# Redistributing the ternary weight blocks over the attention half, and a later matmul for the weight means

### What is the reference?

```python
scores = einsum('bld,sd->bls', inputs, key_param_tokens)
g = gelu(scores, approximate=False)
w = g / norm(g, axis=-1) * sqrt(S)
x = layernorm(x + einsum('bls,sv->blv', w, value_param_tokens))
# FFN: bit_linear(x, w1), depthwise conv over 3 rows, silu, bit_linear(h, w2)
def weight_quant(w):
    scale = 1.0 / clip(mean(abs(w)), 1e-05)
    return clip(round(w * scale), -1, 1) / scale
x = layernorm(x + ffn(x))
```

### Which lines change?

The two reductions over the sums of the weights are split off from `mean_finalize` and stay where they were. The matmul and what follows it come three handed-out steps later. Once the sums are done, the fourth value tile (the call that stands behind the third tile's steps) is followed by four ternary blocks instead of eight. Beside the scores, three of four steps hand out a block; before, every odd step and every eighth did. In the last block what is left is still handed out after the scores, ahead of `load_ffn`.

```diff
-    def mean_finalize():
+    def sums_total():
         O("vector", lambda v: v.reduce_sum(wtot[:, 0:1], wsum[:, 0:nU1], axis=AX.X),
           W(*sums_ok), "ve")
         O("vector", lambda v: v.reduce_sum(wtot[:, 1:2], wsum[:, nU1:nU1 + nU2], axis=AX.X),
           W(*sums_ok), "ve")
+        wst["tot_ok"] = sc.cur("ve")
+
+    def mean_finalize():
         O("tensor", lambda t: t.matmul(pC[:, 8:10], ones_sq[:], wtot[:],
                                        start=True, stop=True),
-          W(sc.cur("ve"), consts_ok, last["pC"]), "pe")
+          W(wst["tot_ok"], consts_ok, last["pC"]), "pe")
...
     means = list(range(nU))
     terns = list(range(nU, 2 * nU))
+    pause = []
 
     def wstep(n, on_act=False):
         for _ in range(n):
             if means:
                 mean_unit(means.pop(0), on_act)
                 if not means:
+                    sums_total()
+                    pause[:] = [None] * 3
+            elif pause:
+                pause.pop()
+                if not pause:
                     mean_finalize()
             elif terns:
                 tern_unit(terns.pop(0))
...
             if later:
                 later.pop(0)()
-            elif i > 0 and (means or ss % 2 or ss % 8 == 0 or i == nA - 1):
+            elif i > 0 and (means or ss % 4 != 2 or i == nA - 1):
                 wstep(1)
...
             if tt == nT - 1 and i + 1 < nA:
-                wstep(8, True)
+                wstep(8 if means else 4, True)
                 later += steps
                 continue
```

### Where does the old version spend its time?

The page is one execution under the profiler, slowest core; times in us unless marked ns, Lnnn a source line. Parts: engine busy times, 40 slices in busy tenths (PEclk is TensorE's granted clock), DMA queues, the critical chain, the costliest instruction groups (busy, mean ns, idle before and its releaser), DMA issues.

```text
span 2045.3 us, 28196 instructions; the slowest of 8 cores (2038.8 to 2045.3 us)
## 1 busy us (share of the span) xinstructions
PE 1869.1 (91%) x8836; PEld 842.4 (41%) x8836; DVE 1344.4 (66%) x1966; ACT 1059.6 (52%) x1431; POOL 618.4 (30%) x628
## 2 busy tenths in 40 slices
PE   6999999989998989899965898998989989899898
PEld 2444444434444444444522343443434434344343
DVE  2237474655667575784596787777867778777692
ACT  4326363531605134061553857848577585766851
POOL 4001101001010010101351744717357273562720
PEclk9999999998999999999987999999999999999999
DMA  9974747454445454557010011011110111101012
GB/s 139 172 184 132 218 134 221 128 156 125 132 137 147 126 158 110 177 137 222 6 41 32 21 42 62 22 41 42 49 55 21 42 42 59 45 21 49 34 42 83
DMA packets 108100, 194.87 MB, mean 95 GB/s; under 512 B 20912, under 2 KB 49584, under 8 KB 106928
## 3 DMA queue, kind: packets, MB, share of 16 engines
q1 hardware_dynamic: 90416, 125.95, 20.6%
q0 software_dynamic: 17536, 67.12, 13.7%
HBM read 167.87 MB, written 50.33 MB: 107 GB/s over the span
## 4 chain that ended last, share of the span: by engine, by line
PE 48%; DVE 17%; issue 11%; ACT 9%; another core or an unknown queue 6%; POOL 5%; DMA 3%; DVEq 1%; POOLq 0%; ACTq 0%; SPq 0%
PE pA L486 16%; PE pB L874 16%; PE pA L802 10%; PE pB L653 4%; DVE Z L735 3%; ACT X L679 3%; DVE X L701 2%; POOL R L712 2%; POOL R L716 2%; ACT R L730 2%; DVE X L663 2%; ACT Z L691 2%; ACT R L686 2%; DMA w2T_sc<-X 1%
## 5 line engine op out<-in xcount | busy, mean ns | idle before, releaser
L653 PE MATMUL pB<-xT_sb,R 128*128 128x512 bf16 x2048 | 492.7, 390 | 73.7 <-DVE X L663 72.5
L874 PE MATMUL pB<-xT_sb,R 128*128 128x512 bf16 x2048 | 458.2, 385 | 44.7 <-ACT R L882 25.6
L802 PE MATMUL pA<-R 128*128 128x512 fp8e4 x2048 | 474.6, 381 | 4.7 <-ACT R L791 4.7
L486 PE MATMUL pA<-R 128*128 128x512 bf16 x1984 | 444.4, 381 | 1.3 <-DVE Z L401 0.8
L712 POOL TENSOR_TENSOR R<-X,R 128x512 f32<-128x512 f32 x240 | 312.5, 1303 | 334.6 <-DVE X L701 304.7
L653 PEld LDWEIGHTS pB<-xT_sb,R 128*128 128x128 fp8e4 x2048 | 199.9, 100 | 341.3 <-issue 127.6
L882 ACT ACTIVATE R<-pB 128x512 bf16<-128x512 f32 x256 | 152.6, 596 | 335.2 <-PE pB L874 334.8
L874 PEld LDWEIGHTS pB<-xT_sb,R 128*128 128x128 bf16 x2048 | 200.5, 99 | 292.4 <-issue 64.2
L802 PEld LDWEIGHTS pA<-R 128*128 128x128 bf16 x2048 | 201.4, 98 | 253.4 <-issue 19.1
L486 PEld LDWEIGHTS pA<-R 128*128 128x128 bf16 x1984 | 194.4, 99 | 234.7 <-issue 8.9
L679 ACT ACTIVATE X<-X,cwb_sb 128x512 f32<-128x512 f32 x256 | 206.5, 806 | 141.5 <-DVE X L663 133.5
(11 more groups left out here) (97 smaller groups left out, 1075.0 us busy)
## 6 DMA issues: line engine op xcount, KB each, us to landing
X<-w1T SPq DMA_DIRECT2D x128, 256.0 KB, 3.7
X<-w2T SPq DMA_DIRECT2D x128, 256.0 KB, 3.7
Z<-x POOLq DMA_DIRECT2D x32, 512.0 KB, 4.7
y_sc<-Z POOLq DMA_DIRECT2D x32, 512.0 KB, 4.1
Z<-y_sc SPq DMA_DIRECT2D x32, 512.0 KB, 3.3
out<-Z SPq DMA_DIRECT2D x32, 512.0 KB, 2.7
xT_sb<-xT POOLq DMA_DIRECT2D x8, 1024.0 KB, 11.6
R<-kT POOLq DMA_DIRECT2D x16, 512.0 KB, 38.0
```

The costliest lines, as they stand in the source:

```text
L486: O("tensor", lambda t: t.matmul(dst, g_sb[:, k * TA + 128 * tt:k * TA + 128 * (tt + 1)], V_sb[:, k * D + dw * h:k * D + dw * (h + 1)], st ...
L653: O("tensor", lambda t, c=c, j=j, lo=lo: t.matmul(pB[:, lo:lo + TA], W1T[:, j * H + 128 * c:j * H + 128 * (c + 1)], yqTw[:, j * TA:(j + 1) ...
L802: O("tensor", lambda t, k=k, h=h, tt=tt, pr=pr: t.matmul(pA[:, 1024 * pr + 512 * h:1024 * pr + 512 * (h + 1)], hq[:, TA * k + 128 * tt:TA ...
L874: O("tensor", lambda t, ss=ss, j=j, lo=lo: t.matmul(pB[:, lo:lo + TA], KT[:, kcol(ss, j):kcol(ss, j) + 128], xT_sb[:, j * TA:(j + 1) * TA] ...
```

### How fast was the old version?

| | |
|---|---|
| time, median of 3 runs | 2047.94 us (2047.64 to 2049.47) |
| profiled execution's own time | 2046.89 us |
| span of its slowest core | 2045.3 us (all cores 2038.8 to 2045.3) |
| TensorE busy (matmul) | 1869.1 us, 91% |
| VectorE busy | 1344.4 us, 66% |
| ScalarE busy | 1059.6 us, 52% |
| GpSimd busy | 618.4 us, 30% |
| HBM read and written | 167.87 MB and 50.33 MB |

### Did it help?

The kernel now needs 1.4% less time.

The changed kernel takes 2020.07 us, median of 4 runs (2018.77 to 2022.72), and the kernel before 2047.94 us; the ratio is 0.9864, with a 95% interval of 0.9844 to 0.9883. The forecast was 2018.4 us. The profiled execution has a span of 2017.1 us on its slowest core (2009.7 to 2017.1 over all cores).

The account below looks back on a forecast made before the run. The prediction took TensorE to bound the attention half, so its waits count: 2047.94 - 10.2 (sums) - 23.0 (score buffers) + 3.2 (denser steps) + 0.5 (late load) = 2018.4 us, range 2012 to 2027.

Parts of the forecast that it names:

- The wait for the sums: TensorE's wait before the matmul of the means, once: moved behind the third value tile, all 10.2 us go.
- The bursts: Eight ternary blocks ahead of the first squares: with four, these come 6.7 us earlier; all 23.0 us of score-buffer waits go.
- the denser steps: Beside each block's scores, 18 units instead of 15: 0.8 us per block given back, 3.2 us in all.
- the late load: Five units behind the last scores hold the FFN weight load back some 10 us; w1 expected in time, 0.5 us added.

### Why was the prediction right, and where its terms were off?

**The main cause.** The change makes the kernel 27.9 us faster (2047.94 to 2020.07 us) because two kinds of wait of TensorE in the attention half go: one of 10.2 us for the sums of the weights, and four of about 5 to 6 us, one at the start of each of the last four blocks' scores. With eight ternary blocks put back in the bursts and all else as changed, the kernel took 2036.0 us and the score waits were 19.7 to 28.3 us again over the cores; with the move of the matmul for the means alone it took 2039.7 us, 8.7 us less than before. This was the forecast's mechanism, and it held.

**The wait for the sums.** The forecast took off 10.2 us because the matmul would stand one value tile later, when the sums are done. In the changed kernel it starts with no idle time before it. By itself it was worth 8.7 us, since three steps of delay also brought the last ternary blocks nearer to the weight load, where 3.1 us of a new wait appeared on one core (0 to 3.1 us over all).

**The bursts.** The forecast took off all 23.0 us, because four blocks fewer bring the first squares forward by about the length of the wait. The score waits fell from 23.0 to 1.3 us. For the denser steps it gave back 3.2 us; these 1.3 us are all that the scores still wait, so that term was too large by 1.9 us. But its ground, that a block at every step costs next to nothing because the last block runs so, does not carry over: with a block at every free step in the last three blocks the row norms waited 12.7 us in two places, and the kernel took 2027.7 us. Three steps in four were affordable there, every step was not. The last block of the kernel before had handed out its last ternary block at the 27th of 32 steps, and it has no load of a next block's inputs, which ran beside the two waits; which of the two made the difference was not tested.

**The term that was missing: the clock.** The sum counted waits only. Behind a wait of 6.33 us the granted clock is 0.50 for 5 us, and eight score matmuls take 3.57 instead of 1.89 us. From the first value matmul of the second block to the last scores the score matmuls are busy 336.7 instead of 343.8 us without the waits: 7.1 us that the sum did not have, and 2.4 us more behind the wait for the sums, where 32 value matmuls took 9.47 instead of 7.07 us. Over the whole kernel the 2048 score matmuls are busy 449.6 instead of 458.2 us, and with the bursts put back 458.0 us again. The Trainium skill, "TensorE: Matmul & The Clock Gate", Part 1, says that the engine's clock has two levels that depend on how busy it has been; the trace agrees, with a granted clock of 1.00 in stretches without waits and 0.50 behind this one.

**The term that was far too small: the late load.** The forecast said that the five blocks left behind the last scores hold the weight load back by some 10 us, that w1 is still in time, and priced this at 0.5 us. The load went out 16.1 us after the last scores instead of 0.8, and w1 was in time. What was overlooked stands behind it: the small loads of the border rows are in the same queue behind all the weights, and TensorE waited 9.0 us for them, and 3.4 us for the row scales that VectorE makes after the five blocks. The stretch from the last scores to the first border matmul grew from 48.15 to 62.25 us, 14.1 us, and slow matmuls behind it took 2.7 us more. Five blocks held back in the kernel before cost about 8 us (ratio 1.0039), without the wait for the row scales: that one came only where dense steps stood ahead of the five blocks. With the border rows loaded ahead of the second weight, the stretch was 53.26 us, and with the five blocks moved behind earlier value tiles 47.63 us, both on another core. The Trainium skill, "DMA: Bandwidth & Descriptors", section "Queues, rings and completion order", says that within a ring descriptors are consumed in order; the traces agree, since the wait went when the order of issue alone was changed.

**The sum as measured.** The profiled cores are different ones, and the changed kernel's was 3.0 us ahead at the first value matmul of the second block (195.17 and 192.17 us), before anything of the change acts. From there to the last scores it took 682.15 instead of 724.55 us, 42.4 us less: 31.8 us of waits, and 10.7 us of faster matmuls, the 7.1 and 2.4 us above among them. Of that 14.1 us were given back before the FFN half and 2.7 us at its start; the rest of the FFN half differs by 0.4 us. That is 28.2 us between the two spans, 3.0 us of it not the change's. The means of the eight cores agree: 41.9 us less to the last scores, 13.2 and 2.2 us given back. So the total came within 2 us of the forecast because two errors had opposite signs, some 11 us of clock that the sum left out and some 16 us behind the last scores that it priced at 0.5; that they nearly cancelled was luck.

### What carries over to other kernels?

Work that fills the gaps of a busy engine belongs where the next consumer has slack: here a burst of eight units in front of the first addition that frees a buffer stalled the scores by 5 to 6 us, and units spread over three steps in four left 1.3 us of waits in all. When units are moved, ask what is issued after the last of them, and look at everything that stands behind that load in its queue, small loads above all: seven loads of 4 KB cost 9.0 us here. Price a stall of several us by its length and by the slow matmuls behind it: 5 to 6 us of wait took 1.4 to 1.7 us more here.

### What was not expected of the hardware?

A wait of 0.62 us left the granted clock at 1.00, one of 6.33 us brought it to 0.50 for 5 us and cost 1.7 us more in the next eight matmuls. The border loads of 4 KB each took 2.7 us to land at best and 26.6 us at worst, behind 8 MB of weights. In the kernel before it was 2.8 to 27.8 us: the loads were no slower after the change, they were issued later after the last scores.
